# Routed instead of dense experts in two SwiGLU mixtures, weights reloaded piece by piece, and recurrence weights laid out on the host

### Which function is being tuned?

```python
# SwiGLU mixture: 8 experts of 176 hidden columns, 2 a token; shared expert of 704
routing_weights, selected = top_k(softmax(x @ Wr), 2)
C = einsum('tk,tke->te', routing_weights, one_hot(selected, 8))
expert_out = vmap(lambda wg, wu, wd: silu(x @ wg) * (x @ wu) @ wd)(Wg, Wu, Wd)
out = einsum('te,eth->th', C, expert_out) + sigmoid(x @ Wsg) * swiglu(x, Sg, Su, Sd)

# ReLU mixture: 8 experts of 1024 hidden columns, 2 a token
gated = relu(einsum('th,ehf->etf', t, w1)) * einsum('th,ehf->etf', t, w3)
out = einsum('eth,te->th', einsum('etf,efh->eth', gated, w2), combine)

# gated recurrence: R = 320
h = silu(x @ w1.T + b1); h = conv(h, conv_w, taps 4, dilation 2) + conv_b
h = rg_lru(h, wa, ba, wx, bx, lam)   # sigmoid gates, then a scan over time
out = h @ w2.T + b2
```

### What does the change do?

- Both SwiGLU mixtures become routed, as the ReLU ones were. The shared expert still runs over all tiles: six token tiles of both pairs ahead of the 23 routed steps and two tiles behind them. Its results gather in PSUM and are added to x; the fetched expert rows are added after them. The expert of a step is a register in the address of its weights.
- A common `Dispatch` scatters, fetches and adds. Fetching waits for the stores of those steps that hold rows, by a value of the plan, and no longer for all of them.
- In the ReLU mixtures the up weights of an expert are overwritten once its last up product is done and the down weights once its last down product is done; the first piece is now rounded with a cast, not with a multiplication by ones.
- The recurrence weights come turned from the host, in one array. The part that holds w1 and 10 of 12 convolution blocks is loaded and rounded during the mixture ahead; the rest is loaded after its last down product. TensorE turns none of them.
- The weights of the attention behind a SwiGLU mixture are asked for in its eighth step. Two DRAM buffers are blanked at the start, from ScalarE's queue.

```diff
+    def vector(self, dve, owner, meanwhile=None):
...
+        v.tensor_copy(self.slots[:, :, :], self.share[:, :, :]).then_inc(self.slots_ready.sem, 1)
...
+        last = self.tiles[0:1, 2, :]
+        for k in range(2):
+            i = v.tensor_scalar(self.stored_by[:, k:k + 1], last[:, E - 1:E], float(1 - k), None, ALU.add)
+        settled(i)
+        settled(v.tensor_scalar(self.stored_by[:, :], self.stored_by[:, :], 1, None, ALU.arith_shift_right))
+        settled(v.tensor_scalar(self.stored_by[:, :], self.stored_by[:, :], 4, None, ALU.logical_shift_left))
+        for k in range(2):
+            i = v.tensor_scalar(self.stored_by[:, k:k + 1], self.stored_by[:, k:k + 1], owner.y_stored[k].base, None, ALU.add)
...
+        owner.plan(v, settled, self.expert, last).then_inc(self.planned.sem, 1)
...
+class Dispatch:
+
...
+    def after(self, pool, tally, value, high):
+
+        pool.wait_ge(tally.sem, pool.value_load(value, min_val=1, max_val=tally.base + high))
+        round_part(self.core, self.mark[:, :], self.core.ones[:, :]).then_inc(self.marked.sem, 1)
+        self.marks += 1
+        pool.wait_ge(*self.marked(self.marks))
+
+    def scatter(self, pool):
+        c, g = self.core, self.core.nc.gpsimd
+        pool.wait_ge(*self.router.slots_ready(1))
+        pool.wait_ge(c.blank_done, 2 * 16 * Setup.BLANKS)
+        for t in range(NT):
+            for j in range(TOPK):
+                g.indirect_dma_start(
+                    self.scattered, bass.IndirectOffsetOnAxis(ap=self.router.slots[:, j, t:t + 1], axis=0),
+                    c.xn[:, t, :], None).then_inc(self.scatter_done.sem, 16)
+
+    def gather(self, pool):
+        c, g = self.core, self.core.nc.gpsimd
+        pool.wait_ge(*self.router.planned(1))
+        for k in range(2):
+            self.after(pool, self.y_stored[k], self.router.stored_by[0:1, k:k + 1], 16 * ((STEPS + 1 - k) // 2))
+        pool.wait_ge(*self.back_free)
+        for j in range(TOPK):
+            for t in range(NT):
+                g.indirect_dma_start(
+                    self.back[j][:, t, :], None, self.mixed,
+                    bass.IndirectOffsetOnAxis(ap=self.router.slots[:, j, t:t + 1], axis=0)).then_inc(self.fetched[j].sem, 16)
+
+    def add_results(self, dve):
+        c, v = self.core, self.core.nc.vector
+        dve.wait_ge(*self.router.share_ready(1))
+        for k in range(2):
+            dve.wait_ge(*self.y_stored[k](16 * ((STEPS + 1 - k) // 2)))
+        for j in range(TOPK):
+            dve.wait_ge(*self.fetched[j](16 * NT))
+            for t in range(NT):
+                if j:
+                    dve.wait_ge(*self.added(t + 1))
+                v.scalar_tensor_tensor(c.x[:, t, :], self.back[j][:, t, :], self.router.share[:, j, t:t + 1],
+                                       c.x[:, t, :], ALU.mult, ALU.add).then_inc(self.added.sem, 1)
+
+
...
+class SwigluMixture(Dispatch):
...
+        def load(s):
+            ge(sp, *self.xT_ready(s - self.DEPTH + 1))
+            sp.dma_start(self.xg[:, s % self.DEPTH, :],
...
+        sp.wait_ge(*self.scatter_done(16 * TOPK * NT))
+        for s in range(self.DEPTH):
+            load(s)
+        for s in range(STEPS + 3):
+            if s + self.DEPTH < STEPS:
+                load(s + self.DEPTH)
+            if s >= 3:
+                store(s - 3)
+            if s == 8 and self.follow:
+                self.follow.sync_ahead(sp)
...
+        for n in range(NE0):
+            if n == NS + self.EARLY:
+                self.scatter(pool)
+            (wa, wd), (a, d) = self.piece(n), self.raw_piece(n)
+            pool.wait_ge(*self.raw_ready[n % 2](48 * (n // 2 + 1)))
+            g.tensor_copy(wa.hi, a)
+            g.tensor_copy(wd.hi, d).then_inc(self.split_hi.sem, 1)
+            pool.wait_ge(*self.split_hi(n + 1))
+            g.tensor_tensor(wa.lo, a, f32(wa.hi), ALU.subtract)
+            g.tensor_tensor(wd.lo, d, f32(wd.hi), ALU.subtract).then_inc(self.split_done.sem, 1)
+        self.gather(pool)
+
...
+        def shared(units, counting):
+            for j in range(len(units) + 2):
+                if j < len(units):
+                    up(units[j])
+                if counting and j == 0:
+                    self.router.count(pe)
+                    pe.wait_ge(*self.router.slots_ready(1))
+                if 1 <= j <= len(units):
+                    turn(units[j - 1])
+                if j >= 2:
+                    down(units[j - 2])
+
...
+        def up2(s, e):
+            pe.wait_ge(*self.split_done(NS + min(s, E - 1) + 1))
+            pe.wait_ge(*self.xT_split(s + 1))
+            ge(pe, *self.h2_ready(s - 1))
+            for k in range(KC):
+                i = product(nc, c.psum[:, self.UP_BANK + s % 2, 0:2 * F0], self.xT[:, s % 2, k, :],
+                            self.wa[:, e + NS, k, :], k == 0, k == KC - 1)
+            i.then_inc(self.up2_ready.sem, 1)
...
+                r = product(nc, c.psum[:, self.Y_BANK + s % 2, 0:C], self.hT[0:self.HALF, s % 2, f, :],
+                            self.we[0:self.HALF, e, f, :], f == 0, f == 1)
+            r.then_inc(self.down2_done.sem, 1)
+
+        shared(self.units[0], True)
+        pe.wait_ge(*self.router.planned(1))
+        place = lambda s: pe.value_load(self.router.experts[0:1, s:s + 1], min_val=0, max_val=E - 1)
+        places = {}
+        for s in range(-2, STEPS + 1):
+            if s + 2 < STEPS:
+                turn_rows(s + 2)
+            if 0 <= s + 1 < STEPS:
+                places[s + 1] = place(s + 1)
+                up2(s + 1, places[s + 1])
+            if 0 <= s < STEPS:
+                turn2(s)
+            if 0 <= s - 1:
+                down2(s - 1, places[s - 1])
...
+        self.router.vector(dve, self, lambda: hidden(self.units[0][0]))
+        shared(self.units[0], 1)
+        take(range(early), len(self.units[0]))
+        for s in range(-2, STEPS):
...
+        take(range(early, NT // 2), self.PAIRS * NT)
+        dve.wait_ge(*self.taken(NT // 2))
+        self.add_results(dve)
 
...
     def gpsimd(self, pool):
...
-                pool.wait_ge(self.router.planned, self.nth + 1)
-            if e >= 2:
-                pool.wait_ge(self.down_done,
-                             pool.value_load(self.router.ends[0:1, e - 2:e - 1], min_val=1, max_val=self.end))
+                self.scatter(pool)
+                pool.wait_ge(*self.router.planned(1))
             for j in range(3):
-                n = self.pieces.start + 3 * e + j
+                n = 3 * e + j
                 w = self.wts[:, e % 2, j * self.PIECE:(j + 1) * self.PIECE]
                 raw = c.raw[:, n % 2, :]
-                pool.wait_ge(self.raw_ready[n % 2], (n // 2 + 1) * 16)
-                hi = round_part(c, w.hi, raw) if j == 0 else g.tensor_copy(w.hi, raw)
-                hi.then_inc(self.split_hi, 1)
-                pool.wait_ge(self.split_hi, n + 1)
-                g.tensor_tensor(w.lo, raw, f32(w.hi), ALU.subtract).then_inc(self.split_done, 1)
...
+                pool.wait_ge(*self.raw_ready[n % 2](16 * (n // 2 + 1)))
+                if e >= 2 and j == 0:
+                    self.after(pool, self.up_ready, self.ends[0:1, E + e - 2:E + e - 1], 2 * STEPS)
+                if e >= 2 and j == 2:
+                    self.after(pool, self.down_done, self.ends[0:1, e - 2:e - 1], STEPS)
+                g.tensor_copy(w.hi, raw).then_inc(self.split_hi.sem, 1)
+                pool.wait_ge(*self.split_hi(n + 1))
+                g.tensor_tensor(w.lo, raw, f32(w.hi), ALU.subtract).then_inc(self.split_done.sem, 1)
+        self.gather(pool)
...
+        if self.follow:
+            self.follow.split_high(act)
...
 class GatedRecurrence:
...
+    def parts(self, piece):
+
+        flat = lambda ap: ap.rearrange("p k n -> p (k n)")
+        raw = self.core.raw[:, :, :].rearrange("p s n -> p (s n)")
+        if piece == 0:
+            return [(self.w1T, raw[:, 0:KC * R]), (self.convT[:, 0:10, :], raw[:, KC * R:self.AHEAD])]
+        found, at = [], 0
+        for to in (self.convT[:, 10:, :], self.waT[:, :, :], self.wxT[:, :, :], self.w2T[:, :, :]):
+            size = to.hi.shape[1] * to.hi.shape[2]
+            found.append((to, self.rest[:, at:at + size]))
+            at += size
+        return found
...
-            sp.dma_start(raw[0:R - 2 * P, 2, :], src[2 * P:R, :]).then_inc(self.loaded, 16)
+        for free in self.prev.raw_free:
+            ge(sp, *free)
+        raw = c.raw[:, :, :].rearrange("p s n -> p (s n)")
+        sp.dma_start(raw[:, 0:self.AHEAD], w["turned"][:, 0:self.AHEAD]).then_inc(self.ahead_loaded, 16)
+        sp.wait_ge(*self.prev.down_done(STEPS))
+        sp.dma_start(self.rest[:, :], w["turned"][:, self.AHEAD:]).then_inc(self.loaded, 16)
...
+    def split_high(self, act):
+        a, n = self.core.nc.scalar, 0
+        for piece in range(2):
+            act.wait_ge(*((self.ahead_loaded, 16), (self.loaded, 16 * self.LOADS))[piece])
+            for to, raw in self.parts(piece):
```

(220 more changed lines are left out.)

734 lines of the change are left out of this document (329 added, 405 removed).

### What did one profiled run look like?

One profiled execution on the slowest core, in us unless ns is written; L12 is line 12 of the kernel. 1 busy time (PEld: TensorE's weight loads), 2 busy tenths in 40 slices (PEclk: granted clock), 3 DMA queues, 4 the chain that ended last, 5 costly groups with the idle time before them and its releaser, 6 DMA issues.

```text
span 2322.0 us, 35814 instructions
## 1 busy us (share of the span) xinstructions
PE 1925.6 (83%) x11550; PEld 1652.3 (71%) x11550; DVE 1213.8 (52%) x2678; ACT 982.4 (42%) x2888; POOL 1068.1 (46%) x722
## 2 busy tenths in 40 slices
PE   4998799978995999997398992994899998289993
PEld 3997688867994787775387781663777876277773
DVE  5445788765445777776332223216577776422222
ACT  1332355532333677775032221333677766222221
POOL 8201654446003555544767703012555543677732
PEclk9998999988997999998598995895999999589997
DMA  4100001012000000010334304000000001234411
GB/s 116 42 0 14 23 24 62 20 39 77 0 0 18 12 23 11 11 41 19 118 120 146 117 21 115 1 0 7 23 13 12 23 5 37 82 125 134 150 43 62
DMA packets 93783, 110.78 MB, mean 48 GB/s; under 512 B 17760, under 2 KB 81568, under 8 KB 93664
## 3 DMA queue, kind: packets, MB, share of 16 engines
q1 hardware_dynamic: 77344, 88.75, 12.3%
q10 hardware_dynamic: 13248, 12.06, 1.6%
q0 software_dynamic: 3072, 8.39, 1.1%
HBM read 94.89 MB, written 14.29 MB: 47 GB/s over the span
## 4 chain that ended last, share of the span: by engine, by line
PE 56%; DVE 16%; ACT 12%; POOL 8%; issue 6%; DMA 1%; SPq 1%; DVEq 0%; ACTq 0%; POOLq 0%
PE psum L76 17%; PE psum L78 16%; PE psum L77 16%; ACT d1a_pr L974 3%; ACT d2a_pr L974 3%; DVE d2a_pT_lo L1062 1%; DVE d1a_pT_lo L1062 1%; PE psum L1362 1%; POOL scattered L1306 1%; PE psum L421 1%; POOL d2m_wts_lo L1321 1%; POOL d1m_wts_lo L1321 1%; DVE stats L164 1%; PE psum L850 1%; DVE xn L182 1%
## 5 line engine op out<-in xcount | busy, mean ns | idle before, releaser
L501 DVE SCALAR_TENSOR_TENSOR s_h<-s_silu,s_r_combine,psum 128x176 f32<-128x176 f32 x192 | 76.2, 398 | 173.9 <-ACT s_silu L472 173.7
L730 POOL TENSOR_TENSOR d2a_pr<-d2a_pr,d2a_col 128x512 f32<-128x512 f32 x64 | 93.9, 1467 | 154.3 <-DVE d2a_col L1087 154.3
L730 POOL TENSOR_TENSOR d1a_pr<-d1a_pr,d1a_col 128x512 f32<-128x512 f32 x64 | 93.9, 1467 | 154.3 <-DVE d1a_col L1087 154.3
L472 ACT ACTIVATE s_silu<-psum 128x176 f32<-128x176 f32 x192 | 60.9, 317 | 224.7 <-PE psum L78 185.2
L76 PE MATMUL psum<-s_wa_lo,xnT_hi 128*128 (+1 forms) x384 | 126.7, 330 | 12.0 <-DVE s_h L501 12.0
L223 PE MATMUL psum<-ident,xn 128*128 128x128 f32 x128 | 31.8, 427 | 116.8 <-DVE xn L182 73.7
L77 PE MATMUL psum<-s_wa_hi,xnT_lo 128*128 (+1 forms) x384 | 125.4, 326 | 0.0
L78 PE MATMUL psum<-s_wa_hi,xnT_hi 128*128 (+1 forms) x384 | 125.3, 326 | 0.0
L1462 DVE TENSOR_TENSOR d1m_hf<-psum,d1m_relu 128x512 f32<-128x512 f32 x46 | 31.8, 692 | 169.3 <-ACT d1m_relu L1413 169.3
L1462 DVE TENSOR_TENSOR d2m_hf<-psum,d2m_relu 128x512 f32<-128x512 f32 x46 | 31.8, 692 | 169.0 <-ACT d2m_relu L1413 169.0
L974 ACT ACTIVATE d1a_pr<-psum,d1a_col 128x128 f32<-128x128 f32 (+1 forms) x256 | 104.2, 419 | 36.4 <-DVE d1a_col L1068 35.5
(11 more groups left out here) (492 smaller groups left out, 7328.7 us busy)
## 6 DMA issues: line engine op xcount, KB each, us to landing
raw<-in_L_ffn_w SPq DMA_DIRECT2D x48, 1024.0 KB, 5.0
raw<-in_L_ffn_wq SPq DMA_DIRECT2D x16, 256.0 KB, 2.9
raw<-in_L_ffn_wo SPq DMA_DIRECT2D x16, 256.0 KB, 2.7
d1m_xg<-scattered ACTq DMA_DIRECT2D x23, 128.0 KB, 2.1
mixed<-d1m_y ACTq DMA_DIRECT2D x23, 128.0 KB, 1.7
d2m_xg<-scattered ACTq DMA_DIRECT2D x23, 128.0 KB, 2.0
mixed<-d2m_y ACTq DMA_DIRECT2D x23, 128.0 KB, 1.7
raw<-in_L_ffn_Wg SPq DMA_DIRECT2D x16, 176.0 KB, 2.4
```

Of the source, the lines that this page charges most:

```text
L472: a.activation(self.silu[:, p, :], c.psum[:, self.UP_BANK + p, 0:F0], ACT.Silu).then_inc(self.silu_ready, 1)
L501: v.scalar_tensor_tensor(self.h[:, t % 2, p * F0:(p + 1) * F0], self.silu[:, p, :], self.router.combine[:, (i - self.first) * 2 + p, t:t + 1],
L730: gp.tensor_tensor(p, p, self.col[:, u % self.SLOTS, 3, :].unsqueeze(2).broadcast_to([P, HG, k]), ALU.mult).then_inc(self.p_ready, 1)
```

### How long did it take before?

| | before |
|---|---|
| median of 3 runs | 2323.04 us |
| profiled execution, its own time | 2323.96 us |
| span of the profile | 2322.0 us |
| mean granted TensorE clock | 0.909 |
| TensorE busy | 1925.6 us (83%), 11550 matmuls |
| VectorE busy | 1213.8 us (52%) |
| ScalarE busy | 982.4 us (42%) |
| GpSimd busy | 1068.1 us (46%) |
| chain that ended last: TensorE, VectorE, ScalarE, GpSimd | 56%, 16%, 12%, 8% |

### Faster or slower?

Run time went down by 7.4%.

The kernel took 2151.22 us (median of 4 runs, 2148.37 to 2153.64) against 2323.64 us before (median of 4 runs): a ratio of 0.9258, 95% interval 0.9242 to 0.9274, 172 us less. The forecast was 2180 us.

The account below looks back on a forecast made before the run. The prediction took TensorE to set the pace in the SwiGLU stages. From 2323 us it took 44 for SwiGLU, 76 for the ReLU mixtures and 23 for the recurrence, giving 2180 us, range 2140 to 2225.

Parts of the forecast that it names:

- TensorE sets the SwiGLU pace: SwiGLU stages: 435 matmuls in 60.00 busy us, 0.138 us each; 48 tiles take 159 us, 16 left take 53 us.
- A routed step estimated at 2.8 us with its place loads: SwiGLU stages: 23 added steps of 16 matmuls at 2.8 us each, 64 us.
- 20 us a stage for the routing plan, filling and fetches: SwiGLU stages: about 10 us for the routing plan, 10 us for filling the pipeline and fetches that stick out.
- SwiGLU fetches hidden behind unused steps and shared tiles: End of SwiGLU stages: last fetches overlap unused steps and four shared tiles; nothing charged beyond the 10 us for filling and fetches.
- Up weights freed earlier and a faster cast in the ReLU mixtures, 20 us a stage: ReLU mixtures: nearly all of TensorE's 16.4 us wait for split weights goes, and some half clock; 20 us a stage.
- Fetches under the unused steps of the ReLU mixtures, 18 us a stage: ReLU mixture tails: 22.5 us of fetches run under unused steps of an estimated 10 us each; 18 us a stage.
- Recurrence, 23 us because only an 18 us norm would be left of the 41 us ahead of the first up product: Recurrence start: loads and transposes leave the 41 us before the first up product, only an 18 us norm stays; 23 us.
- The way to a slower kernel, 7 us a step by round trips between engines: Routed SwiGLU steps: 7 us instead of 2.8 from round trips and register-addressed weights, adding 193 us, about 2373 us; slower: 0.04.

Follow-up runs that it names:

- late weights: Changed kernel, but GpSimd again begins a ReLU expert's first weight piece only after the last down product of the expert two before; 2184.7 us.
- late load: Changed kernel, but the second part of the turned recurrence weights (1.7 MB) is asked for only after the mixture's last results are stored; 2152.75 us.

### Why was the prediction right, and where it was 29 us high?

The main cause of the gain is work taken off TensorE in the two SwiGLU mixtures, which TensorE bounds. They went from 213.6 and 203.5 us to 177.1 and 160.8; with both put back to dense and all else kept, the kernel took 2234.6 us instead of 2151.2. The other half of the gain is waits removed in the ReLU mixtures, shown by two runs, and work removed ahead of the recurrence, read from the traces alone.

The miss of 29 us is a balance. The SwiGLU stages gave 79 us where 44 were forecast, the first ReLU mixture gave 28 where 38 were forecast, the three attentions, put at nothing, gave 4, and the last mixture and the recurrence came out within 1 us, the recurrence in part by luck.

- **TensorE sets the SwiGLU pace: right.** The dense stages ran 435 matmuls in a window of 60 us, all busy, and the routed steps run at the same rate.
- **A routed step estimated at 2.8 us with its place loads: too dear, the largest term that was off.** It measured 2.18 us, which is its 16 matmuls at 0.136 us. The difference of 0.6 us, times 46 steps, is 28 of the 35 us by which the SwiGLU stages beat the forecast. With the places as constants a step took 2.11 us (medians 2.12 against 2.21), so about 0.1 us was to be charged. The kernel's time in that run, 2157.7 us, can't be used for this: it computes other values, later mixtures are planned otherwise, and those took 3.9 and 5.4 us more. The transpose, ScalarE and VectorE work of one step is hidden behind the products of its neighbours.
- **20 us a stage for the routing plan, filling and fetches: near, a little high.** By the trace 48 tiles at 3.31 us became 16 tiles and 23 steps of 2.18, which takes off 159 - 53 - 50 = 56 us; 36.6 and 42.6 arrived, so 19 and 13 us went back. In the first stage, for example, TensorE waits 9.5 and 5.6 us for the router's choice and its slots, where before it waited 5.8 and 2.4 us behind the router, and the sixteen adds at the end take 6.4 us where a copy out of PSUM took 2.5. The blanking was not foreseen: ScalarE issues six blanking DMAs first, and the norm's first scaled rows moved from 14.71 to 19.69 us. How much of these 5.0 us reached the end of the stage was not measured by itself: the run with dense mixtures kept the blanking, and its first stage took 2.7 us more than before (216.3 us against 213.6).
- **SwiGLU fetches hidden behind unused steps and shared tiles: right.** VectorE takes the last result of the shared tiles at 169.89 us and begins the adds at 170.62, with no wait for a fetch. Made to wait for every step, the fetches cost 3.0 and 3.7 us a stage, hardly more than the 3 to 4 us by which these stages differ between runs.
- **Up weights freed earlier and a faster cast in the ReLU mixtures, 20 us a stage: right in mechanism, 2 to 4 us too high.** With GpSimd waiting for the last down product again, and the cast kept, the kernel took 2184.7 us, 16.3 and 18.0 us more in the two stages; the waits for weights in the first were 14.1 us instead of 2.3, and the clock from 1080 to 1260 us was 0.97 of full. The faster cast alone would not have done it: it took these waits only from 16.4 to 14.1 us.
- **Fetches under the unused steps of the ReLU mixtures, 18 us a stage: right, a little low. Left out was what the early recurrence weights cost in the tail of the first.** With fetches that wait for all steps the kernel took 2205.3 us, 21.5 and 21.3 us more in these two stages. The last mixture became 37.3 us shorter in all, the first only 27.8. Of the 9.5 us between them the trace accounts for most: the first mixture's last store landed after 6.87 us instead of 1.72, and one of its adds took 4.2 us instead of 0.47, held while GpSimd worked on one 6.92 us subtraction of the recurrence weights. Holding back the 1.7 MB load let the store land in 1.72 us, and the kernel still took 2152.8 us, because an add then stood for 7.1 us. So the early weights of the recurrence are not free: the subtraction sits on the adds. That it holds them was read from four traces, in which the held add took 4.2, 7.1, 6.9 and 8.3 us and ended 0.3 us behind the subtraction each time; a run without the subtraction was not made.
- **Recurrence, 23 us because only an 18 us norm would be left of the 41 us ahead of the first up product: right in size, partly by luck.** The stage went from 173.8 to 151.1 us, and loads and transposes left the chain. But the norm let the first up product start 9.7 us after x was ready, not 18, which alone would have given 32 us. What came behind it was charged at nothing: VectorE still subtracts the high parts of the remaining weights, and ScalarE takes the first up product only after that and two small steps of the gates, 21.1 us after x is ready against 45.6 before. One of those subtractions took 5.53 us where the next one of the same size took 1.15, while GpSimd's 5.08 us addition of a bias to x ran. The same happened in the runs with late weights, late fetches, constant places and the late load (5.52 to 5.57 us). Before the change VectorE read these weights from PSUM and no such subtraction took over 0.5 us.
- **The way to a slower kernel, 7 us a step by round trips between engines: did not happen.** In the whole first SwiGLU stage TensorE waits 3.0 us for the routed rows' low parts.

The Trainium skill, page "SBUF — State Buffer", section "SBUF: two separate sides", says that VectorE and GpSimd take an exclusive lock on a shared port pair when a VectorE operation has two SBUF inputs and GpSimd reads SBUF, so that the later one stands until the whole instruction of the other is done. The trace agrees: these adds read two SBUF tiles, and the 4209 ns and 7133 ns ones end 0.3 us behind GpSimd's subtraction; the 5.53 us subtraction of VectorE reads two SBUF tiles as well and ends 1.0 us behind GpSimd's addition, about the time that it takes alone.

### What carries over to other kernels?

Where a stage is bound by TensorE and its pipeline reaches across steps, cost a new short step by its matmuls at the rate of the old one (0.137 us here), and add for registers and round trips only what a trace shows. A buffer freed piece by piece can be worth more than a faster operation on it: the early release gave 34 us where the faster cast alone left 14.1 us of waits in a stage. Before work is moved ahead into a tail, look at what VectorE does there: one long GpSimd subtraction in it held an add until its end, and six DMA issues ahead of a square root moved the first scaled rows by 5 us. And when a term comes out right, look whether its parts did: the recurrence gave the 23 us that were forecast, with a norm of 9.7 us instead of 18 and 11 us of other work behind it.

### What was not expected of the hardware?

- A VectorE add of 0.47 us took 4.2 to 8.3 us in four traces while one GpSimd subtraction of 6.9 or 7.0 us ran, and ended 0.3 us behind it each time: the end of GpSimd's single instruction set the delay. At the start of the recurrence a VectorE subtraction took 5.53 us instead of 1.15 beside a GpSimd addition of 5.08 us.
- Blanking DMAs of up to 1 MB each kept ScalarE's queue for 2.4 to 4.3 us apiece, while the first two passed in 0.4 and 0.6 us.
- Matmuls whose weights are addressed by a register ran nearly as fast as those with constant addresses (2.18 against 2.11 us for a step of 16, medians 2.21 against 2.12).
